# Expert layers that gather their rows by a slot table and add their results into a copy of x

**Profile.** The page is one execution under the profiler, slowest core; times in us unless marked ns, Lnnn a source line. Parts: engine busy times, 40 slices in busy tenths (PEclk is TensorE's granted clock), DMA queues, the critical chain, the costliest instruction groups (busy, mean ns, idle before and its releaser), DMA issues. The chain is left out here.

```text
span 2311.0 us, 38680 instructions
## 1 busy us (share of the span) xinstructions
PE 1757.9 (76%) x9408; PEld 1328.1 (57%) x9408; DVE 1388.5 (60%) x2811; ACT 923.1 (40%) x2696; POOL 1112.8 (48%) x1168
## 2 busy tenths in 40 slices
PE   5299994777675384668999999999974099999970
PEld 3154442333364252336777777777754099999970
DVE  6265331223385144357888888888763088888853
ACT  0200000000021020127777777777521089999950
POOL 5776777777071403027777777777403600000016
PEclk9999997888895695788999999999985599999995
DMA  9995433332212594337777777777432376666635
GB/s 372 401 252 108 115 84 82 91 82 69 50 42 88 156 269 123 125 96 209 200 200 201 200 200 202 200 200 200 114 132 102 125 265 232 225 225 232 228 106 150
DMA packets 174246, 390.16 MB, mean 169 GB/s; under 512 B 64951, under 2 KB 117704, under 8 KB 157503
## 3 DMA queue, kind: packets, MB, share of 16 engines
q1 hardware_dynamic: 88722, 180.05, 22.7%
q0 software_dynamic: 57824, 142.00, 21.8%
q10 hardware_dynamic: 27554, 66.40, 10.9%
HBM read 285.28 MB, written 103.06 MB: 168 GB/s over the span
## 5 line engine op out<-in xcount | busy, mean ns | idle before, releaser
L347 POOL DMA_INDIRECT adj_dram<-ga_row,ga_to x416 | 398.6, 958 | 153.7 <-issue 118.9
L627 PE MATMUL bank<-ga_adj,h 125*128 125x512 f32 (+1 forms) x700 | 293.9, 570 | 97.2 <-issue 96.8
L517 DVE TENSOR_TENSOR sideT<-sideT,bank 128x512 f32<-128x512 f32 (+1 forms) x196 | 119.0, 619 | 283.6 <-PE bank L627 283.6
L627 PEld LDWEIGHTS bank<-ga_adj,h 125*128 125x128 f32 x700 | 131.3, 198 | 250.8 <-issue 250.3
L1750 PE MATMUL bank<-af_wv,af_hot 128*125 128x264 f32 x928 | 255.1, 397 | 21.1 <-issue 15.5
L1479 POOL DMA_INDIRECT m1b_back<-m_y_dram,m_place x50 | 48.1, 963 | 417.3 <-PEq L1466 402.3
L766 ACT ACTIVATE gc_low<-gc_emb 125x512 f32<-125x512 f32 x25 | 15.8, 631 | 553.9 <-DVE gc_emb L701 553.9
L1324 PE MATMUL bank<-m1e_xT,m1e_w 128*128 128x256 f32 x1536 | 230.6, 287 | 6.8 <-DVE m1e_xT L1437 6.1
L1343 PE MATMUL bank<-m1e_w,m1e_hid 128*128 128x256 f32 x1536 | 224.8, 283 | 0.0
L1716 POOL DMA_INDIRECT x<-kv_dram,step_src x180 | 188.6, 1048 | 54.9 <-issue 53.9
L1324 PEld LDWEIGHTS bank<-m1e_xT,m1e_w 128*128 128x128 f32 x1536 | 204.3, 194 | 8.0 <-DVE m1e_xT L1437 6.5
(11 more groups left out here) (353 smaller groups left out, 3542.7 us busy)
## 6 DMA issues: line engine op xcount, KB each, us to landing
adj_dram<-zero SPq DMA_DIRECT2D x25, 1562.5 KB, 17.0
ga_adj<-adj_dram ACTq DMA_DIRECT2D x25, 1367.2 KB
m1e_w2raw<-in_m_w SPq DMA_DIRECT2D x32, 1028.0 KB, 7.2
h<-in_m_w SPq DMA_DIRECT2D x32, 1024.0 KB, 5.4
m_x_dram<-zero SPq DMA_DIRECT2D x9, 1562.5 KB, 12.8
m0e_w<-in_m_w SPq DMA_DIRECT2D x56, 192.5 KB, 3.3
h<-m_x_dram SPq DMA_DIRECT2D x32, 256.0 KB, 6.9
m_y_dram<-zero ACTq DMA_DIRECT2D x32, 256.0 KB, 2.3
```

The lines of the kernel that those rows point to most:

```text
L347: pool.indirect_dma_start(s.adj_dram, bass.IndirectOffsetOnAxis(to[:, b:b + 1], 0), total[:, b:b + 1], None).then_inc(landed[k], 16)
L517: v.tensor_tensor(here, here, bank, ALU.add).then_inc(added, 1)
L627: last = nc.tensor.matmul(s.bank[u % BANKS][:, 0:b - a], stat, adj[0:rows, j % SLOTS_A, a:b], start=(j == lo), stop=(j == hi - 1))
```

**Starting point.**

| what | value |
|---|---|
| median of three runs | 2317.33 us |
| the profiled execution's own time | 2312.74 us |
| its span | 2311.0 us |
| mean granted clock of TensorE | 0.885 |
| busy over the span: TensorE, VectorE, ScalarE, GpSimd | 76%, 60%, 40%, 48% |
| first expert layer, from gate to read-back | about 684 to 930 us |
| second expert layer, from gate to the end | about 1720 to 2311 us |

**Computes.**

```python
def _L0_ffn_ref(x, router_w, router_b, W1, b1, W2, b2):      # 32 experts, hidden 64
    logits = xf @ router_w.T + router_b
    idx = jnp.argmax(logits, axis=-1)
    h = relu(xf @ W1[idx] + b1[idx])
    out = relu(h @ W2[idx] + b2[idx])

def _L1_ffn_ref(x, Wg, bg, W1, b1, W2, b2):                  # 8 experts, hidden 1024, K = 2
    gate_scores = jnp.einsum('bsd,ed->bse', x, Wg) + bg
    topk_scores, topk_idx = jax.lax.top_k(gate_scores, K)
    topk_probs = jax.nn.softmax(topk_scores, axis=-1)
    combine = jnp.sum(topk_probs[..., None] * jax.nn.one_hot(topk_idx, E, dtype=x.dtype), axis=-2)
    for e in range(E):
        h = jax.nn.relu(jnp.einsum('bsd,hd->bsh', x, W1[e]) + b1[e])
        y = jnp.einsum('bsh,dh->bsd', h, W2[e]) + b2[e]
        out = out + combine[..., e:e + 1] * y
x = x + _L0_gnn_ref(_layernorm(x), ...)
x = x + _L0_ffn_ref(_layernorm(x)[None], ...)[0]
x = x + _L1_gnn_ref(_layernorm(x), ...)
x = x + _L1_ffn_ref(_layernorm(x)[None], ...)[0]
```

**Modification.** The tensors in which rows lay sorted by expert are gone as far as the input is concerned. `gate_scores` stores each normalized row group in row order (`h_dram`), and in the second expert layer a copy of x (`back_dram`). `choose` also makes a table that gives, for each slot of each tile, the number of its row: a row's place is split into a high part (which 128 slots) and a low part (which of them), ScalarE makes a one-hot of the low part, VectorE one of the high part times the row number (and the expert's weight), and TensorE adds their products over all rows. A tile then gathers its rows from `h_dram` by that table. In the second layer a tile's results are scaled by the weight and added by indirect DMA with an add into `back_dram`, one add behind the other, and at the end `back_dram` is copied to the output; `gather_back` stays in the first layer only. Parts of the diff that only declare names are left out.

```diff
+        m.slot_node = sb("slotnode", [128, m.tiles * m.sub], I32)
+        m.slot_prob = sb("slotprob", [128, m.tiles * m.sub])
+        m.h_dram = nc.dram_tensor(f"{m.name}_h_dram", (N + 128, D), F32, kind="Internal").ap()
+        m.back_dram = nc.dram_tensor(f"{m.name}_back_dram", (N + 128 if m.wide else rows + SPARE * NT, D), F32,
+                                     kind="Internal").ap()
         gate_scores(nc, t, s, m)
         choose(nc, s, m)
         if m.wide:
-            split_expert_tiles(nc, t, s, m)
+            split_expert_tiles(nc, t, s, m, out)
         else:
             expert_tiles(nc, t, s, m)
-        gather_back(nc, s, m, out)
+            gather_back(nc, s, m)
...
-        flat = m.x_dram[0:m.tiles * m.rows, :].rearrange("x f -> (x f)")
-        piece = s.zero.shape[1]
-        whole = m.tiles * m.rows * D // 128
-        flat = flat.rearrange("(p y) -> p y", p=128)
-        cuts = [(a, min(a + piece, whole)) for a in range(0, whole, piece)]
-
         @block.sync
         def _(sp):
             sp.dma_start(gate[:, :, :], t[m.name + "_gate"].rearrange("(k p) e -> p k e", p=128)).then_inc(loaded, 16)
             sp.dma_start(bias[:, :], t[m.name + "_gate_b"].to_broadcast([P, EX])).then_inc(loaded, 16)
-            for a, b in cuts:
-                sp.dma_start(flat[:, a:b], s.zero[:, 0:b - a]).then_inc(zeroed, 16)
-            spare = m.y_dram[m.tiles * m.rows:, :].rearrange("x f -> (x f)").rearrange("(p y) -> p y", p=128)
-            sp.dma_start(spare, s.zero[:, 0:2 * SPARE * m.top * NT]).then_inc(zeroed, 16)
-            sp.wait_ge(zeroed, 16 * (len(cuts) + 1))
+
+            sp.dma_start(m.h_dram[N:, :], s.zero[:, 0:D]).then_inc(placed, 16)
+            placings = 1
+            if m.wide:
+                sp.dma_start(m.back_dram[N:, :], s.zero[:, 0:D]).then_inc(placed, 16)
+                rows = m.back_dram[0:N, :].rearrange("(n p) f -> p n f", p=P)
+                for n in range(0, NT, GT):
+                    for a, b in split_rows():
+                        sp.dma_start(rows[a:b, n:n + GT], s.x[a:b, n * D:(n + GT) * D]
+                                     .rearrange("p (n f) -> p n f", f=D)).then_inc(placed, 16)
+                placings += 1 + 2 * NT // GT
+            else:
+                spare = m.back_dram[m.tiles * m.rows:, :].rearrange("x f -> (x f)").rearrange("(p y) -> p y", p=128)
+                sp.dma_start(spare, s.zero[:, 0:2 * SPARE * NT]).then_inc(placed, 16)
+                placings += 1
+
+            def stores(q, k, loop):
+                sp.wait_ge(h_in, done(q, RING))
+                for a, b in split_rows():
+                    sp.dma_start(m.h_dram[ds(q * P + a, b - a), :], h_slot[a:b, k, :]).then_inc(stored[k], 16)
+
+            for k in range(RING):
+                sp.sem_inc(stored[k], 32)
+            stages(sp, NT, [(0, stores)])
+            for k in range(RING):
+                sp.wait_ge(stored[k], (len(range(k, NT, RING)) + 1) * 32)
+            sp.wait_ge(placed, 16 * placings)
...
-                dve.wait_ge(h_kept, free(q))
+                dve.wait_ge(stored[k], (loop + 1) * 32)
...
-        @block.gpsimd
-        def _(pool):
-            def keeps(q, k, loop):
-                pool.wait_ge(h_in, done(q, RING))
-                pool.sem_inc(carry, 1)
-                pool.tensor_copy(s.h[:, ds(q * D, D)], h_slot[:, k, :]).then_inc(h_kept, 1)
-
-            pool.sem_inc(h_kept, RING)
-            stages(pool, NT, [(0, keeps)])
-            pool.wait_ge(h_kept, done(NT - 1, RING))
...
+        TS, V, GN = m.tiles * m.sub, m.top, 5
+        pieces = [(k, n) for k in range(m.top) for n in range(0, NT, GN)]
+        node_no = sb("nodeno", [P, NT])
+        vals = sb("vals", [P, m.top, NT, V])
+        high, low = (sb(nm, [P, m.top, NT]) for nm in ("high", "low"))
+        apart = sb("apart", [P, SLOTS, GN, 128])
+        place_hot = sb("placehot", [P, SLOTS, GN, 128])
+        of_slot = sb("ofslot", [P, SLOTS, GN, V, TS])
+        unused = sb("unused", [128, 1])
+        none = sb("none", [128, TS])
...
+            v.tensor_copy(m.place[0:P, :, :], place_f[:, :, :])
+
+            link(v.tensor_scalar(high[:, :, :], place_f[:, :, :], 1.0 / 128, 0.5 / 128 - 0.5, ALU.mult, ALU.add))
+            link(v.tensor_scalar_add(high[:, :, :], high[:, :, :], ROUND))
+            link(v.tensor_scalar_add(high[:, :, :], high[:, :, :], -ROUND))
+            v.scalar_tensor_tensor(out=low[:, :, :], in0=high[:, :, :], scalar=-128.0, in1=place_f[:, :, :],
+                                   op0=ALU.mult, op1=ALU.add).then_inc(split_ok, 1)
+            for k in range(m.top):
+                ins = v.tensor_copy(vals[:, k, :, 0], node_no[:, :])
+                if m.top == 2:
+                    ins = v.tensor_copy(vals[:, k, :, 1], m.prob[:, k, :])
+            link(ins)
+            for i, (k, n0) in enumerate(pieces):
+                if i >= SLOTS:
+                    dve.wait_ge(put, i - SLOTS + 1)
+                for n in range(GN):
+                    ins = v.scalar_tensor_tensor(out=of_slot[:, i % SLOTS, n, :, :],
+                                                 in0=s.col[0:P, 0:TS].unsqueeze(1).broadcast_to([P, V, TS]),
+                                                 scalar=high[:, k, n0 + n:n0 + n + 1],
+                                                 in1=vals[:, k, n0 + n, :].to_broadcast([P, V, TS]),
+                                                 op0=ALU.is_equal, op1=ALU.mult)
+                ins.then_inc(slots_ok, 1)
...
+            dve.wait_ge(put, len(pieces))
+            link(v.tensor_scalar(none[:, :], s.bank[4][:, 0:TS], 0.0, unused[:, 0:1], ALU.is_equal, ALU.mult))
+            if m.top == 2:
+                v.tensor_copy(m.slot_prob[:, :], s.bank[4][:, TS:2 * TS])
+            link(v.scalar_tensor_tensor(out=m.slot_node[:, :], in0=s.bank[4][:, 0:TS], scalar=-1.0, in1=none[:, :],
+                                        op0=ALU.add, op1=ALU.add))
...
+            act.wait_ge(split_ok, 1)
+            for i, (k, n0) in enumerate(pieces):
+                if i >= SLOTS:
+                    act.wait_ge(place_ok, i - SLOTS + 1)
+                for n in range(GN):
+                    ins = nc.scalar.activation(apart[:, i % SLOTS, n, :], s.col[0:P, :], ACT.Abs,
+                                               bias=low[:, k, n0 + n:n0 + n + 1], scale=-1.0)
+                ins.then_inc(apart_ok, 1)
+                act.wait_ge(apart_ok, i + 1)
+                if i >= SLOTS:
+                    act.wait_ge(put, i - SLOTS + 1)
+                nc.scalar.activation(place_hot[:, i % SLOTS, :, :], apart[:, i % SLOTS, :, :], ACT.Relu, bias=1.0, scale=-1.0
+                                     ).then_inc(place_ok, 1)
...
+                pe.wait_ge(place_ok, i + 1)
+                pe.wait_ge(slots_ok, i + 1)
+                for n in range(GN):
+                    last = nc.tensor.matmul(s.bank[4][:, 0:V * TS], place_hot[:, i % SLOTS, n, :],
+                                            of_slot[:, i % SLOTS, n, :, :].rearrange("p v t -> p (v t)"),
+                                            start=(i == 0 and n == 0), stop=(i == len(pieces) - 1 and n == GN - 1))
+                last.then_inc(put, 1)
...
-            def row_loads(i, half):
-                sp.dma_start(x_in[:, half * PAIR:(half + 1) * PAIR, :], x_tiles[:, ds(i * PAIR, PAIR), :]
-                             ).then_inc(x_ok[half], 16)
-
             for q in range(m.ring):
                 loads(q, q)
-            sp.wait_ge(sent, 16 * NT * m.top)
-            for i in range(m.ring // PAIR):
-                row_loads(i, i)
             with sp.Fori(1, T // m.ring) as j:
-                for i in range(m.ring // PAIR):
-                    for k in range(i * PAIR, (i + 1) * PAIR):
-                        loads(j * m.ring + k, k)
-                    row_loads(j * (m.ring // PAIR) + i, i)
+                for k in range(m.ring):
+                    loads(j * m.ring + k, k)
 
         @block.gpsimd
         def _(pool):
 
-            for n in range(NT):
-                for k in range(m.top):
-                    pool.indirect_dma_start(m.x_dram, bass.IndirectOffsetOnAxis(m.place[:, k, n:n + 1], 0),
-                                            s.h_mem[:, n * D:(n + 1) * D], None).then_inc(sent, 16)
+            for q in range(T):
+                if q >= m.ring:
+                    pool.wait_ge(turned, done(q - m.ring))
+                pool.indirect_dma_start(x_in[:, q % m.ring, :], None, m.h_dram,
+                                        bass.IndirectOffsetOnAxis(m.slot_node[:, q:q + 1], 0)
+                                        ).then_inc(x_ok[q % m.ring], 16)
...
+            def gathers(q):
+                if q >= RING:
+                    pool.wait_ge(turned, done(q - RING, RING))
+                for i in range(SUB):
+                    pool.indirect_dma_start(x_in[:, q % RING, i, :], None, m.h_dram,
```

(107 more changed lines are left out.)

18 lines of the change are left out of this document (4 added, 14 removed).

**Outcome.** Change in run time: +2.2%.

With the change the kernel took 2373.94 us (median of four runs, 2364.76 to 2377.22), 1.0222 times the kernel before, 95% interval 1.0177 to 1.0266: slower by about 2%, where 2233 us had been forecast. One thing is needed to read the ratios: the kernel before by itself took anything from 2298 to 2359 us in 27 further runs, 17 of them 2353 to 2359 us, with mean granted TensorE clocks from 0.884 down to 0.853, and the ratios use only those of its runs that are within 1.5% of its fastest.

The account below looks back on a forecast made before the run. TensorE was taken to bound the second layer's tiles at 12 us each. The terms, -30 - 61 - 45 + 14 + 27 + 8 + 3 = -84 us, gave 2233 us, range 2195 to 2275.

Parts of the forecast that it names:

- The stretches that only write rows to their places go: Ahead of each expert layer's tiles: GpSimd's indirect writes, 33 and 65 us, go; about 30 and 61 us returned.
- The slot table costs 14 and 27 us: Both expert layers: ScalarE makes 25 and 50 one-hot differences at 0.39 us, plus wide Relus; estimated 14 and 27 us.
- The second gate stage loses 8 us to the copy of x: Second gate stage: a 3.2 MB copy of x precedes the row stores on which VectorE's ring waits; estimated 8 us.
- Behind the last tile 22 to 26 us: End of second layer: last tile's two adds (6 us), then copy (about 16 us), replace the 70 us read-back; 45 returned.
- TensorE still bounds the tiles at 12 us, 3 us for friction: Second layer's tiles: two scalings a tile bring VectorE to about 278 of 300 us, TensorE still bounds; 3 us for friction.
- The first layer's tiles go on as before: First expert layer's tiles: the forecast sum held no term for a change in their time.
- The strongest way against it: Second layer: adds issued only after the previous lands, 8.5 us each, 17 us a tile, kernel near 2390 us; slower 0.07.

**Why the prediction was wrong.**

**The main cause** is that a tile of the second expert layer came to take 16.2 us for 12.0: its two adds into memory go one behind the other, and the result buffers of VectorE, and with them TensorE, wait for the second to land. In that layer's steady part TensorE was busy for 253 of 300 us, where it had been busy for 300. With the adds of a tile issued together, to two tensors, a tile took 12.0 us and the kernel 2253.8 us; with the results stored and read back as before, and everything else of the change kept, again 12.0 us a tile and 2303.9 us, against 2373.9 with the change. **The second cause** is the clock of TensorE in the first expert layer: it stayed at its lower level (0.50, that is 1.2 GHz) for all 155 us of the stage, and six unused matmuls ahead of it brought the stage to 91.6 us and the kernel to 2309.3 us, so inside the change the lower clock cost 63 us. Against the 110 us of that stage in the profile before, which had the higher clock for most of it, the stage was 45 us longer. Of the 141 us by which the forecast was missed, the second layer's tiles make some 113 and the first layer's some 43; the other terms gave back about 15.

Point by point, as the prediction put it:

- *The stretches that only write rows to their places go, 30 and 61 us.* Right: they are gone, and in the first layer TensorE starts 3.1 us after the first gather's issue (764.24 to 767.30).
- *The slot table costs 14 and 27 us.* Right, a little high: the two stages grew by 11.3 and 24.3 us. ScalarE's differences took 386 ns each, as the similar group in attention (394 ns, on 128x125 elements, which the prediction wrote as 125x125) had let one expect, and its wide Relu 736 ns.
- *The second gate stage loses 8 us to the copy of x, which goes ahead of its row stores.* The size was right (9.1 us, together with the read-back and the attention ahead of it), and what is waited for is the issue, not the landing that the prediction took as its measure: SyncE needs 9.7 us to issue the ten transfers, and only behind them gives VectorE its first free buffers; VectorE waited 9.73 us.
- *Behind the last tile 22 to 26 us.* Near: from the last result on VectorE (2340.72) to the end it was 29.7 us, of which the copy took 12.6; the adds of two tiles were queued ahead of it, not of one.
- *TensorE still bounds the tiles at 12 us, 3 us for friction.* This step failed. VectorE was not the reason: with the results stored and read back as before, and both added scalings kept, it was busy for 221 of 250 us, less than the 278 of 300 forecast, and TensorE for 250 of 250. The step took about 4 us for an add and let two a tile fit into 12 us. The first does take 4.2 us. The second took 11.7: 5.6 of issue, and 6 to land behind two weight loads of 1 MB. The prediction's landing time, about 3 us from the start of the issue, came from the last gather of the kernel before, where the DMA engines were 0.34 busy and no weight load was under way. In the change's trace an add lands 2.5 us after the end of its issue where no load is under way, and about 6 us after it beside the loads (DMA engines 0.81 busy at 273 GB/s). The 27 or so long tiles cost some 110 us, more than the whole forecast gain.
- *The first layer's tiles go on as before.* Not even a term of the sum, put at nothing without a reason, and the second failure. The trace before had the stage's clock at 0.50 in its first 5 us, at 1.00 from 10 us on, and back at 0.50 in its last 23: a clock that can go either way, with a tile at 1.43 us or 2.62.
- *The strongest way against it, adds of 8.5 us each and a kernel near 2390 us,* is what happened in the second layer: the two adds took 4.2 and 11.7 us, 8 on average. That the kernel's 2373.9 us is so near was partly luck: the rival priced 5 us more for each of 32 tiles, 160 us, where 113 came from the adds and 43 from the first layer's clock, which it did not name. Its chance of 7% was too low: nothing in the rows bounded the time of an add beside weight loads, and 6 us for each of the two would already have filled the 12 us of a tile.

That GpSimd's second issue grows to 5.6 us adds to the wait but is not its root. In the change's timeline that issue ends 1.5 us after VectorE has gone from its run of two-operand instructions to one that reads the matmul accumulators (2061.53 to 2063.08), and 1.55 us is what an undisturbed issue takes; with plain writes the same holds with 1.0 us. With one-operand copies in place of the two-operand instructions the second issue took 1.7 us, and a tile still took 14.2 us; as the copies were also shorter and had gaps around that issue, this shows neither that the two operands hold it nor what the hold alone costs. With both adds issued together and the two-operand instructions in place the second issue took 1.6 us in the steady tiles, and an issue took 4.3 us in the two cases where it met a long run of them without a gap. The Trainium skill ("SBUF — State Buffer", section "Who interferes with whom") says that a VectorE instruction with two operands in SBUF contends with a GpSimd instruction that reads SBUF, for a port that the first to come holds to its end. The runs agree in kind, where VectorE's instructions follow each other without a gap, and show no such hold of length where gaps stand between them. But the hold lasts for the whole run, some 4 us, where the longest of its instructions takes 0.69 us, and that the port is what holds the issue is not shown.

On the clock, the Trainium skill ("TensorE: Matmul & The Clock Gate", section "What's actually happening") says that the lower clock is the default and activity releases it. The rows agree on the two levels. That the profile lists TensorE as busy is not enough for the higher one, though: in a stretch of 90 us for which it lists TensorE as busy for 90, the clock stayed at 0.50. The same stage in the same code ran at 1.00 after six 512-column matmuls had gone before it, and in one run also without them; what decides is not shown.

**What to carry to other kernels.**

Before results are returned by transfers that wait for each other, price the whole chain of one tile beside everything else that is then on the DMA engines, and hold it against the tile's time: here one chain of 4.2 + 11.7 us stood against 12.0. A buffer that is freed only when such a transfer has landed turns that chain into the pace of the engines behind it. And read the granted clock of every stage that a change touches, even where it only changes how the work arrives: a stage of small matmuls can stay at the lower clock from its first tile to its last.

**What the runs showed of the hardware.**

- TensorE, busy for 90 of 90 us with matmuls of 128 and 256 columns, stayed at half the clock (2.62 us a tile); after six 512-column matmuls the same tiles ran at 1.00 (1.43 us a tile: 330 matmuls in 59 us, eight a tile). Of 17 executions of kernels that had this stage as the change has it, 16 show a low mean clock over the kernel (0.865 to 0.873); one rose by itself (0.899).
- In the kernel before with the six unused matmuls, the raised clock was lost when gaps came (TensorE busy for 8.84 of 10 us, DMA engines 0.94), and did not return in the 105 us or so to the end of the stage.
- An indirect add of 128 rows of 1 KB: issue 1.55 to 1.63 us, landed 2.3 to 2.5 us later without weight loads beside it; beside two loads of 1 MB, 9.5 us after its start, or 11.7 with an issue of 5.6. The same transfer as a write: issue 1.0 us, landed 1.7 us later.
- With gathers issued tile by tile the first layer's middle ran without a gap on TensorE, all its transfers together at 328 GB/s, where writing the rows to their places first and loading them two tiles at a time had given 262 and 272 GB/s with TensorE busy for 83 and 91%, both at full clock.
